# TensorE takes two pairs of expert tiles at a time in a mixture-of-experts stage

**Profile.** The page is one execution under the profiler, slowest core; times in us unless marked ns, Lnnn a source line. Parts: engine busy times, 40 slices in busy tenths (PEclk is TensorE's granted clock), DMA queues, the critical chain, the costliest instruction groups (busy, mean ns, idle before and its releaser), DMA issues. The chain is left out here.

```text
span 1550.2 us, 28820 instructions
## 1 busy us (share of the span) xinstructions
PE 1248.6 (81%) x7917; PEld 810.6 (52%) x7971; DVE 925.6 (60%) x2986; ACT 704.6 (45%) x1274; POOL 852.1 (55%) x1056
## 2 busy tenths in 40 slices
PE   5999984999994478898889896699993887888751
PEld 3655553777773235454545453366652665656521
DVE  5778671222121589999999983677763443443349
ACT  1111112666562269898888894111110555555400
POOL 1575645444443767777776531357664666666600
PEclk9999996999997589999999999699996999999975
DMA  9992324899895211111111000322333777777668
GB/s 369 394 371 101 118 94 136 282 296 299 264 296 170 66 40 46 44 35 48 44 37 40 14 1 1 151 101 91 111 121 124 219 237 233 232 235 234 207 235 324
DMA packets 111516, 250.47 MB, mean 162 GB/s; under 512 B 23008, under 2 KB 56416, under 8 KB 110048
## 3 DMA queue, kind: packets, MB, share of 16 engines
q0 software_dynamic: 43008, 127.71, 24.2%
q1 hardware_dynamic: 61696, 116.43, 23.2%
q10 hardware_dynamic: 6752, 5.61, 1.1%
HBM read 134.58 MB, written 115.08 MB: 161 GB/s over the span
## 5 line engine op out<-in xcount | busy, mean ns | idle before, releaser
L252 POOL DMA_INDIRECT sorted_x<-r_xn,rows x256 | 256.7, 1003 | 194.6 <-DVE rows L352 108.7
L837 DVE TENSOR_TENSOR e_h<-e_sg,e_p_u 128x128 f32<-128x128 f32 x192 | 55.2, 287 | 339.9 <-ACT e_sg L816 336.7
L743 POOL DMA_INDIRECT results<-e_y,e_dest x192 | 184.1, 959 | 101.3 <-DVE e_dest L857 56.2
L783 PE MATMUL e_p_u<-up,e_xT 128*128 x1536 | 207.6, 279 | 1.5 <-DVE e_hT L843 1.5
L775 PE MATMUL e_p_x<-ident,e_xt 128*128 128x128 f32 x768 | 128.0, 291 | 94.7 <-DMA e_xt<-sorted_x 93.3
L783 PEld LDWEIGHTS e_p_u<-up,e_xT 128*128 128x128 f32 x1536 | 189.1, 194 | 3.4 <-issue 3.3
L1226 DVE TENSOR_REDUCE a_mx<-a_p_s 128x2 f32<-128x512 f32 x256 | 172.2, 682 | 15.2 <-PE a_p_s L1481 13.6
L775 PEld LDWEIGHTS e_p_x<-ident,e_xt 128*128 128x128 f32 x768 | 82.7, 143 | 163.2 <-DMA e_xt<-sorted_x 134.4
L812 ACT ACTIVATE e_xT<-e_p_x 128x512 f32<-128x512 f32 x192 | 114.6, 597 | 112.4 <-PE e_p_x L775 110.4
L491 ACT ACTIVATE r_hT<-r_p_g 128x512 f32<-128x512 f32 x60 | 35.8, 597 | 284.7 <-PE r_p_u L523 284.7
L823 ACT ACTIVATE e_y<-e_p_y 128x512 f32<-128x512 f32 x192 | 114.6, 597 | 95.5 <-PE e_p_y L797 94.0
(11 more groups left out here) (207 smaller groups left out, 2302.1 us busy)
## 6 DMA issues: line engine op xcount, KB each, us to landing
sorted_x<-r_scratch SPq DMA_DIRECT2D x48, 528.0 KB, 16.6
e_xt<-sorted_x POOLq DMA_DIRECT2D x96, 264.0 KB, 4.4
e_xt<-sorted_x SPq DMA_DIRECT2D x96, 264.0 KB
e_dn<-in_dn SPq DMA_DIRECT2D x384, 64.0 KB, 3.9
results<-e_y POOLq DMA_DIRECT2D x96, 256.0 KB, 3.6
c_yk<-results SPq DMA_DIRECT2D x16, 1024.0 KB, 7.9
up<-in_up SPq DMA_DIRECT2D x2, 4096.0 KB, 21.5
up<-in_up SPq DMA_DIRECT2D x8, 1024.0 KB, 5.2
```

What stands on the lines that cost most here:

```text
L252: pool.indirect_dma_start(io.sorted_x[:, :], bass.IndirectOffsetOnAxis(ap=st.rows[:, k, t:t + 1], axis=0), xn[:, t, :], None).then_inc(sca ...
L743: pool.indirect_dma_start(io.results[:, :], bass.IndirectOffsetOnAxis(ap=dest[:, i:i + 1], axis=0), y[p % 4][:, j, :], None).then_inc(y_ou ...
L783: last = nc.tensor.matmul(p_u[c2][:, j * P:(j + 1) * P], xT[c2][:, j, c, :], st.up[:, ds(at[j] + c * 2 * F, 2 * F)], start=(c == 0), stop= ...
```

**Old kernel.**

| what | before |
|---|---|
| time, median of 3 (lowest to highest) | 1547.75 us (1545.3 to 1554.68) |
| the profiled execution: its time, its span | 1551.98 us, 1550.2 us |
| busy share: PE, PEld, DVE, ACT, POOL | 81%, 52%, 60%, 45%, 55% |
| first expert stage, 300 to 360 us: TensorE busy, matmuls | 60.00 us, 458 |
| the same stretch: ScalarE busy, VectorE busy, granted clock | 38.05 us, 13.19 us, 1.00 |
| second expert stage, 1300 to 1360 us: TensorE busy, matmuls | 48.80 us, 363 |
| the same stretch: ScalarE busy, VectorE busy, granted clock | 31.15 us, 24.21 us, 1.00 |

**Task.**

```python
E, F, K = 64, 64, 4
logits = flat @ router_w
scores = softmax(logits)
_, topk_idx = top_k(logits + router_bias, K)
...
g = silu(einsum('nd,edf->nef', flat, wg))
u = einsum('nd,edf->nef', flat, wu)
routed = einsum('ne,nef,efd->nd', comb, g * u, wd)
...
x = x + 0.5 * ffn(layernorm(x))
x = x + attn(layernorm(x))
x = x + 0.5 * ffn(layernorm(x))
```

**Change tried.** TensorE's loop body covers two pairs: rows, up products and hidden transpose of one, the same of the next, and then the down products of two pairs. Two of the buffers `hT` become four. The order of ScalarE, VectorE, GpSimd and the queues stays. The diff:

```diff
--- before.py
+++ after.py
@@ -645,7 +645,7 @@
         dn = [m.sb(n + f"dn{i}", [P, D]) for i in range(4)]
         sg = [m.sb(n + f"sg{i}", [P, 2, F]) for i in range(2)]
         h = [m.sb(n + f"h{i}", [P, 2, F]) for i in range(2)]
-        hT = [m.sb(n + f"hT{i}", [P, P]) for i in range(2)]
+        hT = [m.sb(n + f"hT{i}", [P, P]) for i in range(4)]
         y = [m.sb(n + f"y{i}", [P, 2, D]) for i in range(4)]
         p_x = [m.ps(n + f"p_x{i}", [P, 2, KC, P]) for i in range(2)]
         p_u = [m.ps(n + f"p_u{i}", [P, 512]) for i in range(2)]
@@ -762,43 +762,63 @@
             pe.sem_inc(up_done, 2)
             pe.sem_inc(hT_done, 2)
 
-            def stage(s, q, live):
+            def rows(s, q):
                 b = q % 2
-                if live[1]:
-                    _, at = nc.values_load_multi_w_load_instructions(
-                        st.where_up[0:1, ds(2 * (s - 1), 2)], engines=(mybir.EngineType.PE,), min_val=0,
-                        max_val=(E - 1) * KC * 2 * F, skip_runtime_bounds_check_because=held)
-                if live[0]:
-                    pe.wait_ge(x_in[q], (s - q) * 4 + 16)
-                    for j in range(2):
-                        for c in range(KC):
-                            last = nc.tensor.transpose(p_x[b][:, j, c, :], xt[q][:, j, c * P:(c + 1) * P], st.ident[:, :])
-                    last.then_inc(xT_done, 1)
-                if live[1]:
-                    p, c2 = s - 1, 1 - b
-                    pe.wait_ge(xT_copied, p + 3)
-                    wait(pe, hT_copied, p + 1)
-                    for j in range(2):
-                        for c in range(KC):
-                            last = nc.tensor.matmul(p_u[c2][:, j * P:(j + 1) * P], xT[c2][:, j, c, :],
-                                                    st.up[:, ds(at[j] + c * 2 * F, 2 * F)],
-                                                    start=(c == 0), stop=(c == KC - 1), skip_group_check=True)
-                    last.then_inc(up_done, 1)
-                if live[2]:
-                    p = s - 2
-                    pe.wait_ge(h_done, p + 3)
-                    nc.tensor.transpose(p_h[b], h[b][:, :, :].rearrange("p j f -> p (j f)"), st.ident[:, :]).then_inc(hT_done, 1)
-                if live[3]:
-                    p, c2, q3 = s - 3, 1 - b, (q - 3) % 4
-                    pe.wait_ge(hT_copied, p + 3)
-                    pe.wait_ge(dn_in[q3], (p - q3) * 8 + 32)
-                    wait(pe, y_ready, p - 1)
-                    for j in range(2):
-                        last = nc.tensor.matmul(p_y[c2][:, j, 0:D], hT[c2][j * F:(j + 1) * F, :], dn[q3][j * F:(j + 1) * F, :],
-                                                start=True, stop=True)
-                    last.then_inc(down_done, 1)
-
-            steps(pe, stage, 3)
+                pe.wait_ge(x_in[q], (s - q) * 4 + 16)
+                for j in range(2):
+                    for c in range(KC):
+                        last = nc.tensor.transpose(p_x[b][:, j, c, :], xt[q][:, j, c * P:(c + 1) * P], st.ident[:, :])
+                last.then_inc(xT_done, 1)
+
+            def up(p, b, at):
+                pe.wait_ge(xT_copied, p + 3)
+                wait(pe, hT_copied, p + 1)
+                for j in range(2):
+                    for c in range(KC):
+                        last = nc.tensor.matmul(p_u[b][:, j * P:(j + 1) * P], xT[b][:, j, c, :],
+                                                st.up[:, ds(at[j] + c * 2 * F, 2 * F)],
+                                                start=(c == 0), stop=(c == KC - 1), skip_group_check=True)
+                last.then_inc(up_done, 1)
+
+            def hidden(p, b):
+                pe.wait_ge(h_done, p + 3)
+                nc.tensor.transpose(p_h[b], h[b][:, :, :].rearrange("p j f -> p (j f)"), st.ident[:, :]).then_inc(hT_done, 1)
+
+            def down(p, q):
+                b = q % 2
+                pe.wait_ge(hT_copied, p + 3)
+                pe.wait_ge(dn_in[q], (p - q) * 8 + 32)
+                wait(pe, y_ready, p - 1)
+                for j in range(2):
+                    last = nc.tensor.matmul(p_y[b][:, j, 0:D], hT[q][j * F:(j + 1) * F, :], dn[q][j * F:(j + 1) * F, :],
+                                            start=True, stop=True)
+                last.then_inc(down_done, 1)
+
+            def two(s, q):
+
+                real = lambda p: not isinstance(p, int) or 0 <= p < NPAIR
+                for a in range(2):
+                    if real(s + a - 1):
+                        _, at = nc.values_load_multi_w_load_instructions(
+                            st.where_up[0:1, ds(2 * (s + a - 1), 2)], engines=(mybir.EngineType.PE,), min_val=0,
+                            max_val=(E - 1) * KC * 2 * F, skip_runtime_bounds_check_because=held)
+                    if real(s + a):
+                        rows(s + a, q + a)
+                    if real(s + a - 1):
+                        up(s + a - 1, (1 + a) % 2, at)
+                    if real(s + a - 2):
+                        hidden(s + a - 2, a)
+                for a in range(2):
+                    if real(s + a - 3):
+                        down(s + a - 3, (q + a + 1) % 4)
+
+            for s in range(0, 8, 2):
+                two(s, s % 4)
+            with pe.Fori(0, (NPAIR - 8) // 8) as i:
+                for q in range(0, 8, 2):
+                    two(8 * i + 8 + q, q % 4)
+            for s in range(NPAIR, NPAIR + 4, 2):
+                two(s, s % 4)
 
         @block.scalar
         def _(act):
@@ -840,7 +860,7 @@
                 if live[2]:
                     p = s - 2
                     v.wait_ge(hT_done, p + 3)
-                    nc.vector.tensor_copy(hT[b][:, :], p_h[b]).then_inc(hT_copied, 1)
+                    nc.vector.tensor_copy(hT[(q - 2) % 4][:, :], p_h[b]).then_inc(hT_copied, 1)
                 if live[0] and scatters:
 
                     v.wait_ge(xT_done, s + 3)
```

**Effect.** The kernel now needs 6.8% more time.

| what | before | after |
|---|---|---|
| median (lowest to highest) | 1548.89 us (1545.3 to 1554.68) | 1654.76 us (1654.0 to 1655.49) |
| span of the profiled execution | 1550.2 us | 1652.4 us |
| first expert stage, first to last copy of xT | 217.9 us | 292.2 us |
| second expert stage, first to last copy of xT | 265.4 us | 293.0 us |

The changed kernel is slower: its time is 1.068 of that before, 95% interval 1.0645 to 1.0714, 106 us. The spans differ by 102 us, and the two expert stages account for it: 74.3 us in the first, 27.6 us in the second. Both now take the same time, though before they had different bounds.

A forecast was written before the change was run, and what follows sets the result against it. It took TensorE to bound the first expert stage before, a ScalarE-order loop after, and rows from memory the second. 1547.75 + 26 (first stage) + 4 (second) = 1578 us, range 1556 to 1593.

The forecast's parts named there:

- a loop along ScalarE's order: First expert stage: ScalarE's fixed order closes a loop of 5.00 us for two pairs, against 4.46; 26 us more.
- the way: Whole kernel: slower by over 1%, given a chance of 0.79.
- the head of the loop: ScalarE, first stage: the first y of two waits for both up products and hidden transposes; the next xT stands behind it.
- what the first up products of a round wait for: First stage: y, xT, silu, y, xT, silu run back to back, 3.01 us; hidden copy counted for second-half up products, 3.52.
- the release of y: First stage, down products to y: half of 0.70 us of down products, 0.35, and y starting 0.05 behind their end.
- the second stage: Second expert stage: new loop of 2.5 us a pair fits under 2.81; 4 us allowed for down weights' buffer freed later.
- The saving: TensorE: about one gap before the down products in two saved, 0.17 us each, 8 us; not counted inside the loop.
- The rival that forecast 1524 us: First stage: ScalarE has slack, TensorE stays the bound and loses 0.25 us of gaps per pair, 24 us; faster over 1%: 0.09.

**Why the prediction was wrong: right loop, one wait missed and one term halved.**

It forecast slower, 1578 us (1556 to 1593); 1654.76 us were measured, 106 us over the kernel before where 30 had been summed. Of the 30, 26 were for the first expert stage, from a loop along ScalarE's order of 5.00 us for two pairs, and 4 for the second. The stages became 74.3 and 27.6 us longer.

**The main cause.** TensorE now takes the down products of two pairs behind two up products and two hidden transposes, while ScalarE still takes y ahead of the next xT and silu, and VectorE still takes the product h ahead of the hidden copy on which the next up products wait. That closes a loop of about 6.2 us for two pairs, against 4.46 in the first stage and 5.62 in the second. With the down products put back into their own stage, and the rest of the change kept, the kernel took 1546.81 us, against 1549.06 us before. With ScalarE's order alone set to TensorE's it took 1592.76 us, with VectorE's order alone turned round 1587.49 us, and with both 1585.16 us. With GpSimd also asking for rows ahead of the stores it took 1553.58 us, against 1550.32 us before. That request alone, made early in the changed kernel, changed nothing (1654.74 us).

**Right: the way, and the head of the loop.** That the first y holds up xT and silu behind it was the forecast mechanism, and setting ScalarE's order alone gave back 62 us. It holds only together with VectorE's order: turning that alone gave back 67 us with y still ahead. The Trainium skill, "PSUM — Partial Sum Buffer", section "Engine vs sequencer instructions", calls the queues of ScalarE and VectorE strictly first in, first out. The trace agrees: a silu whose up products ended at 400.16 started at 401.91, behind y and xT.

**Wrong step: what the first up products of a round wait for.** The prediction lined up y, xT, silu, the second y, xT and silu back to back, so that the first up products could start when xT was copied, and asked for the hidden copy only at the second up products. Both wait for it, and the second silu waits for the first up products. From the start of y, the sum had the second up products 3.47 us later (3.52 less 0.05); the trace has 405.19 - 400.94 = 4.25 us. In front of the first up products TensorE idles 1.05 us for the hidden copy.

**Mis-sized: the release of y.** Half of the 0.70 us of down products, 0.35, plus 0.05 was put between the start of the down products and y. That misread the row: its 0.70 us are four products, all of one pair, so there was nothing to halve. It took 0.75 us (400.19 to 400.94) and 0.83 us (406.39 to 407.22), as long as when a single pair was done (0.75 before, 403.28 to 404.03). From the up products to the down products the sum had 1.13 us and the trace 1.20. These three make the round: 0.78 more to the second up products, 0.07 more to the down products, 0.43 more to y, 1.28 over the 5.00 forecast: 6.28 us. This is one of the longer rounds; most took 6.19 or 6.20. In 48 rounds that would be some 83 us over 4.46. The stage grew by 74.3 only: its first three rounds were shorter (3.42 to 5.49 us from xT to xT), and some rounds of before were longer than 4.46 (up to 7.33).

**Wrong step: the second stage.** The forecast loop of 2.5 us a pair would have fitted under the 2.81 us in which rows come, so only 4 us were allowed there, for down weights that are freed later. The real loop, 3.1 a pair, doesn't fit: the stage became 27.6 us longer. The wait of the transposes for rows, 66.9 us in 200 before, fell to 0.4 us in 200.

**Not seen: a second loop behind the first.** In the first stage rows are asked for behind the store of a y. With the down products a stage later, that request is later too. With ScalarE's and VectorE's orders both repaired the stage was still 32 us longer than before, and the transposes' weight loads waited 45.4 us in 180 for rows; asking ahead of the stores took this wait away. With one order repaired the rows were late as well (34.9 and 41.5 us in 180), so those two times don't price the orders one by one.

**The saving.** The gap ahead of the down products did become half as frequent (29 in 180 us against 78, for a quarter less work done). It was worth nothing in the end: with ScalarE, VectorE and GpSimd all following TensorE's order, the kernel took 1.0024 of before (1.0004 to 1.0044). There a new wait of the up products' weight loads, 12.3 us more in 180, stands against the 12.5 us saved in two kinds of gap; that the one ate the other is read from the traces and not tried. The rival that forecast 1524 us, that ScalarE has slack, TensorE stays the bound and gains a quarter microsecond a pair, is refuted by the changed kernel itself, and that gain did not appear with the orders repaired either.

**What to carry to other kernels.**

When one engine's order changes, write out for every instruction all that it waits for, and walk the other engines' fixed orders around until the chain comes back to its start: a wait left out of the loop counts in every round. A copy that frees a shared bank is such a wait, even where its result is not needed until much later. Requests for input that stand behind a store inherit the delay of that store, so a repair of one loop can end at the next; measure the repairs together and not only one by one.

**What the runs showed of the hardware.**

Eight down products in one run took 1.13 us, where four took 0.70, so a second pair adds 0.43; but the first y started only 0.75 to 0.83 us behind the start of the run, no earlier than when the pair was alone (403.28 to 404.03, 405.51 to 406.34). And matmuls that wait for a copy on VectorE started 0.24 to 0.25 us behind the copy's end (402.71 to 402.96, 404.95 to 405.19, 404.52 to 404.77). What either is made of isn't shown here.
